# A decoder block on one core: the second half of the agent scores moved ahead of a routed unit's down-product

### What is the reference?

```python
# agent attention: 16 heads of 64, 8 agents for a sequence of 64
agent = q.reshape(b, h, POOL, t // POOL, d).mean(axis=3)
p1 = softmax(einsum('bhid,bhjd->bhij', agent * SCALE, k))
v_agent = einsum('bhij,bhjd->bhid', p1, v)
p2 = softmax(einsum('bhid,bhjd->bhij', q * SCALE, agent))
out = einsum('bhij,bhjd->bhid', p2, v_agent)            # then @ Wo + bo
...
# experts: 16 of inner width 64, the 2 best of the 2 best groups, and a shared expert
h = silu(einsum('td,edi->tei', xf, We1) + be1) * (einsum('td,edi->tei', xf, We3) + be3)
yo = einsum('tei,eid->ted', h, We2) + be2
y = einsum('te,ted->td', combine, yo)
z = silu(xf @ ws1 + bs1) * (xf @ ws3 + bs3) @ ws2 + bs2
return (y + z).reshape(shape)
x = x + attn(layernorm(x)); x = x + xattn(layernorm(x), ctx); x = x + ffn(layernorm(x))
```

### Which lines change?

On TensorE, the blocks `scores_1(g, 2)`, `scores_1(g, 3)` and `scores_2(g, 1)` stood behind unit 3. They now stand between `weight(e, 1)` and `down_to(e, 1)`. No other engine's order and no instruction is changed.

```diff
                     last.then_inc(fulled("combS"), 1)
                     pe.wait_ge(combT_ready, 3 * e + 1)
                     weight(e, 1)
+                if g is not None:
+                    scores_1(g, 2)
+                    scores_1(g, 3)
+                    scores_2(g, 1)
+                if e is not None:
                     down_to(e, 1)
                     weight(e, 2)
                 unit(e, 3)
                 if g is not None:
-                    scores_1(g, 2)
-                    scores_1(g, 3)
-                    scores_2(g, 1)
                     unit(e, 4)
                     unit(e, 5)
                     turn_probs(g, 0)
```

### Where does the old version spend its time?

One profiled execution on the slowest core, in us unless ns is written; L12 is line 12 of the kernel. 1 busy time (PEld: TensorE's weight loads), 2 busy tenths in 40 slices (PEclk: granted clock), 3 DMA queues, 4 the chain that ended last, 5 costly groups with the idle time before them and its releaser, 6 DMA issues.

```text
span 1163.5 us, 22091 instructions
## 1 busy us (share of the span) xinstructions
PE 975.4 (84%) x9023; PEld 768.2 (66%) x9069; DVE 791.6 (68%) x1841; ACT 576.3 (50%) x1148; POOL 227.7 (20%) x220
## 2 busy tenths in 40 slices
PE   6656889969897889978899698978899788996687
PEld 5543678737785577846787486855777477864566
DVE  3256866687766976678666877669766877568454
ACT  5335645357434664357453574346643574445322
POOL 6001410035000520024100340005200231004200
PEclk9896989979999999979899799989999899997789
DMA  5300010000100010000100000000100000000000
GB/s 145 78 1 1 2 37 1 10 10 6 33 10 10 2 37 1 10 10 2 37 10 1 10 26 13 10 10 2 37 1 10 11 2 1 10 2 10 1 1 19
DMA packets 28902, 18.36 MB, mean 16 GB/s; under 512 B 7649, under 2 KB 27394, under 8 KB 28802
## 3 DMA queue, kind: packets, MB, share of 16 engines
q1 hardware_dynamic: 26914, 12.48, 4.1%
q0 software_dynamic: 1280, 4.20, 1.2%
q10 hardware_dynamic: 608, 0.27, 0.1%
HBM read 12.62 MB, written 4.19 MB: 14 GB/s over the span
## 4 chain that ended last, share of the span: by engine, by line
PE 55%; DVE 25%; ACT 12%; POOL 3%; issue 3%; SPq 1%; DMA 0%; another core or an unknown queue 0%; DVEq 0%; POOLq 0%
PE banks L510 8%; PE banks L491 5%; PE banks L674 5%; PE banks L492 4%; PE banks L493 4%; DVE mx L1219 3%; PE banks L648 3%; PE banks L624 3%; DVE PXUT L1220 3%; ACT M L865 3%; PE banks L606 3%; PE banks L767 2%; DVE lx L1231 2%; PE banks L541 2%; DVE sil L1164 2%
## 5 line engine op out<-in xcount | busy, mean ns | idle before, releaser
L872 ACT ACTIVATE sil<-banks,b 128x512 f32<-128x512 f32 x144 | 99.6, 691 | 219.0 <-PE banks L493 216.8
L510 PE MATMUL banks<-w,hT 128*128 128x128 f32 x1152 | 156.8, 280 | 25.4 <-DVE hT L1171 22.8
L510 PEld LDWEIGHTS banks<-w,hT 128*128 128x128 f32 x1152 | 154.0, 196 | 22.2 <-DVE hT L1171 12.9
L1164 DVE SCALAR_TENSOR_TENSOR sil<-banks,b,sil 128x512 f32<-128x512 f32 x128 | 95.9, 749 | 103.1 <-ACT sil L872 94.2
L865 ACT COPY M<-banks 128x512 f32<-128x512 f32 x208 | 123.0, 609 | 81.0 <-PE banks L624 64.9
L389 POOL DMA_DIRECT2D out_x<-xn x16 | 12.9, 809 | 551.6 <-DVE xn L1177 551.6
L426 POOL TENSOR_TENSOR PXUT<-PXUT,rx 128x512 f32<-128x512 f32 x80 | 87.2, 1117 | 102.1 <-DVE rx L1233 102.1
L1171 DVE TENSOR_TENSOR hT<-sil,banks 128x512 f32<-128x512 f32 x128 | 87.9, 687 | 17.9 <-PE banks L500 11.4
L624 PE MATMUL banks<-ident,PXUT 128*128 128x128 f32 x384 | 64.4, 308 | 29.8 <-ACT M L865 24.0
L598 PE MATMUL banks<-maskb,pick 32*64 32x512 bf16 x512 | 45.0, 487 | 47.1 <-ACT PXUT L928 28.2
L624 PEld LDWEIGHTS banks<-ident,PXUT 128*128 128x128 f32 x384 | 45.4, 154 | 52.4 <-ACT M L865 34.2
(11 more groups left out here) (199 smaller groups left out, 2046.6 us busy)
## 6 DMA issues: line engine op xcount, KB each, us to landing
xin<-in_x SPq DMA_DIRECT2D x8, 512.0 KB, 4.2
cin<-in_ctx SPq DMA_DIRECT2D x8, 512.0 KB, 5.4
out_x<-xn POOLq DMA_DIRECT2D x16, 256.0 KB, 2.8
KQ<-in_L_attn_Wqkv SPq DMA_DIRECT2D x3, 512.0 KB, 5.3
KQ<-in_L_ffn_We SPq DMA_DIRECT2D x2, 512.0 KB, 4.5
KQ<-in_L_attn_Wo SPq DMA_DIRECT2D x1, 512.0 KB, 8.0
w<-in_L_ffn_We SPq DMA_DIRECT2D x1, 512.0 KB
woM<-xwT SPq DMA_DIRECT2D x16, 8.0 KB, 1.8
```

The costliest lines, as they stand in the source:

```text
L510: mm(ps(name)[:, P * t:P * t + P], hT[:, k % 2, P * t:P * t + P], w2[:, pair[k], :], start=(n == 0 and t == 0), stop=False, skip_group_che ...
L872: nc.scalar.activation(sil[:, k % 2, :], ps(f"H1_{k}")[:], ACT.Silu, bias=b1[:, pair[k]:pair[k] + 1]).then_inc(sil_ready, 1)
L1164: V.scalar_tensor_tensor(sil[:, k % 2, :], ps(f"H3_{k}")[:], b3[:, p:p + 1], sil[:, k % 2, :], ALU.add, ALU.mult).then_inc(hid_ready, 1)
```

### How fast was the old version?

| | |
|---|---|
| time, median of 3 runs (lowest, highest) | 1166.43 us (1164.69, 1166.88) |
| the profiled execution: time, span | 1165.22 us, 1163.5 us |
| busy: PE (TensorE matmul) | 975.4 us, 84% |
| busy: DVE (VectorE) | 791.6 us, 68% |
| busy: ACT (ScalarE) | 576.3 us, 50% |
| mean granted TensorE clock, share of full speed | 0.921 |
| chain that ended last, by engine | PE 55%, DVE 25%, ACT 12% |

### What did the forecast say?

TensorE sets the pace except for one 2.81 us hole; 1.4 us of moved work plus about 1.5 us of clock, less VectorE's share, gives 2.6 us over seven passes, 18 us: 1148 us, range 1142 to 1159.

### Faster or slower?

Change in run time: -1.4%.

The changed kernel takes 1149.93 us (median of 4 runs, 1143.7 to 1152.35) against 1165.56 us before: a ratio of 0.9859, 95% interval 0.9836 to 0.9882, or 15.6 us less. The profiled execution took 1152.35 us, with a span of 1150.6 us and a mean granted clock of 0.921, the same as before. Busy times hardly move (PE 975.8 us, DVE 788.8, ACT 577.3); over the whole profiled execution it is idle time that goes.

A forecast was written before the change was run, and what follows sets the result against it.

The forecast's parts named there:

- The clock: Behind unit 1's hole: if the clock stays full, product rows fall from 0.63 to 0.40 us, about 1.5 us less.
- The moved work: Scores moved into the hole: 2.9 us gone behind unit 3, down-product 1.5 us later, 1.4 us gained a pass.
- The gap was filled as forecast: TensorE's 2.81 us hole before unit 1's down-product: scores run there from about 571.7, as VectorE's order frees their banks.
- the clock would stay up with the scores in the gap: Condition behind the hole; if only the clock falls, some 1 us a pass is left, 1159 us.
- The feeding of VectorE and ScalarE: Rival in the experiments: gain comes from feeding the second softmax half earlier; without the filled hole, 1148 to 1155 us.
- VectorE, with its second softmax half closer behind unit 3: VectorE's second softmax half directly follows unit 3 and holds up units 4 and 5 by 0.3 to 0.9 us.
- The clock's price: The fallen clock behind the hole, about 1.5 us, counted within 2.6 us for each of seven passes.
- the gain of the early part would reach the end whole: TensorE reaches unit 4 about 2.9 us earlier; 2.6 us taken for each of seven passes, 18 us.

The follow-up runs named there:

- a second series: The changed kernel run once more, unaltered, for a second trace and more times: 1149.42 us (5 runs), ratio 0.9878 to before.

### Why was the prediction right?

The forecast was 1148 us (1142 to 1159), faster. Measured were 1149.93 us and, in a second series, 1149.42.

**The main cause** is that TensorE no longer stands nearly idle while VectorE prepares the hidden tile of unit 1. This gives two gains of like size in the early part of a pass: work moved into idle time, and a clock that no longer falls behind it. In the early part of a pass, from the turns of the routing weights to the first pooling product, the kernel before took 21.50 us on average and the changed one 18.71, 2.79 us less as a mean over the seven passes of the loop that hold both an expert layer and the next group's attention: 19.5 us in all.

- **The clock, 1.33 us a pass** (21.50 - 20.17). Behind a gap of 2.81 us, empty but for one short weight product, the granted clock was 0.68 over 5.3 us, a mixture of TensorE's two levels, 1.2 and 2.4 GHz; with the scores in the gap it was 1.00. In six of seven passes of the kernel before, the clock fell and cost 1.6 us; in the seventh, with the same gap, it stayed up. With one score block multiplied a second time in the gap and no work taken away anywhere, this part of the pass took 20.17 us, 9.3 us less over the seven passes, and the kernel 1152.68 us instead of 1164.06.
- **The moved work, 1.46 us a pass** (20.17 - 18.71). The scores' 2.9 us leave the place behind unit 3, and unit 1's down-product starts 1.5 us later. With the scores multiplied in the gap and again at their old place, this part took 21.67 us and the kernel 1167.05: the clock's gain paid for the later down-product and no more.

**The gap was filled as forecast.** The prediction read the gap as 2.81 us of nothing behind a weight product; in fact the 2.81 us hold that product, and the run that kept the gap and records the product has 1.19 us of idle time before it (ScalarE's copy) and 1.24 us behind it. Its sum is not touched by this, since it let the scores start only behind the copy and the product. The scores could run because VectorE's order puts the first softmax half, which frees their banks, ahead of unit 1's hidden tile. About 1.2 us of the gap was to remain, for ScalarE's copy of the routing weights; 1.19 us did. The down-product was to start 1.5 us later; it was 1.50. Unit 4 was to start 2.9 us earlier; it was 3.06. That the clock would stay up with the scores in the gap was put as a condition, without a row that showed it; it held in every pass.

**The feeding of VectorE and ScalarE is not the cause.** With the scores directly behind the down-product, earlier for the softmax than before but with the gap left, the kernel took 1165.17 us, no different from before, and in five of seven passes the scores themselves ran at the fallen clock: 3.54 us instead of 1.95. In the two passes in which the clock stayed up, the scores ended 2.7 us earlier than in the like pass before, and the early part took 20.11 us instead of 20.16.

**Terms that were mis-sized.** The forecast took 2.6 us a pass, 18 us in all; the first trace against the trace before shows 12.9, the medians 15.6 and 14.5. Three terms were off:

- VectorE, with its second softmax half closer behind unit 3, was to hold up units 4 and 5 and take 0.3 us back. TensorE does wait for VectorE in unit 5 (0.87 us), but the waits behind it went from 0.60 and 0.29 us to 0.20 us in all, so that nothing is lost: from unit 4 to the pooling product a pass needs 10.12 us before and 10.14 after.
- The clock's price was counted in all seven passes; one pass had not paid it.
- That the gain of the early part would reach the end whole was taken for granted. The rest of the pass was 113.59 us before and 114.37 in the changed kernel: 0.8 us a pass, 5.5 us of the 19.5, came back. Another 1.1 us lies ahead of the first and behind the last routing turns. The last part of a pass took 20.1 us at a clock of 1.00 in two of six passes before and 21.1 us at 0.92 in the four others; in the changed kernel it takes 21.1 us at 0.92 in all six. The cross attention took 48.7 to 49.4 us before, and 49.4 in all six.

So the sum came close in part by luck: the early part gave 19.5 us where 18 were forecast, and the loss behind it, which the forecast did not have, went the other way.

The loss behind the early part is only partly explained. The rows say that the clock is lower there, with the same instructions in the same order, and the kernel before shows the same times at the same clock in two of its passes (a rest of 114.35 and 114.32 us at 0.925), so that a delay of another kind is not needed. In the two traces the clock's gain in the early part (9.3 us) is for the larger part spent again in the rest (5.5 us): the mean granted clock of the whole execution was 0.921 before and 0.921 and 0.919 in the changed kernel. The kernel with one block moved alone has a rest of 113.84 us, the one with a block multiplied twice 112.90. Runs of the changed kernel lie between 1143.7 us (mean clock 0.936) and 1152.7 us (0.921). So the rest of a pass varies with the clock from one kernel and execution to the next. But both traces of the changed kernel, of executions of 1152.35 and 1152.65 us, had the same 114.4 us, where another trace was expected to differ, and no execution below 1150 us was traced; whether the new order itself favours the lower clock there was not settled.

On the clock, the Trainium skill ("TensorE: Matmul & The Clock Gate", Part 1, What's actually happening) says that the throttled level is the default and that activity lifts it, and that the hardware's looking is not aligned with the start of a kernel. The trace agrees with the first: the level fell behind the nearly empty gap, and did not fall where a score block stood in it. It fits the second: the same gap in the same kernel cost the clock in six passes and not in a seventh.

### What carries over to other kernels?

Price a hole on TensorE at the idle time that moved work can fill, plus what the clock does behind the hole: here up to 1.6 us a pass on top of a gain of 1.46 us. In this kernel a third of the movable work already kept the clock behind the hole, and even products whose result is thrown away paid: 1152.68 us instead of 1164.06. And when a stretch is made shorter, measure the rest of the pass and its clock before counting the gain as whole: 5.5 of 19.5 us came back here.

### What did the runs show of the hardware?

- The same gap in the same program (2.81 us) was followed by the full clock in one pass of seven and by a clock of 0.68 to 0.71 over the next 5.3 us in the six others.
- One weight product in the middle of the gap (idle 1.19 us before it and 1.24 us behind) did not keep the clock in five of seven passes of the kernel with the scores behind the down-product; with a score block of 1.05 us beside it (idle 1.19 and 0.34 us) it stayed up in all seven.
- The price of the fall was alike in the two cases seen: about 1.6 us with up-products behind the hole (0.63 instead of 0.40 us each), and 1.59 us with score products (3.54 instead of 1.95 us).
- A clock that stays up in one part of a pass did not raise the mean of the execution in either trace of the changed kernel (0.921 and 0.919, before 0.921): the early part went from 0.93 to 1.00 and the rest from 0.93 to 0.91. With one block multiplied twice the mean was 0.943.
